# Shifting w1 of experts 3 to 7 on GpSimd with a broadcast row, in place of a TensorE matmul per expert

## The chip, the cores and the metric

One Trainium2 chip, eight cores. Every core runs the same program on its own sequence of 512 tokens by 128 features, with its own copy of all weights. The time is device microseconds of the slowest core. Engines are named as in the profile: PE (TensorE), DVE (VectorE), ACT (ScalarE), POOL (GpSimd), SP (SyncE, which here only issues transfers).

## The reference

Per sequence x (512 x 128), all in float32:

```
ffn(v):  logits = v @ gate_w.T + gate_b        # 8 experts
         gates  = top 2 of softmax(logits), other experts 0
         h_e    = relu(v @ w1[e] + b1[e])      # w1[e] is 128 x 512
         y_e    = h_e @ w2[e] + b2[e]          # w2[e] is 512 x 128
         return sum over e of gates[:, e] * y_e
x = x + 0.5 * ffn(layernorm(x))
x = x + attention(layernorm(x))    # linear attention, second order Taylor features, 8 heads of 16
x = x + 0.5 * ffn(layernorm(x))
```

## The kernel before

Every expert is computed for every token, and the gates weight the results. The kernel keeps activations transposed (features on partitions, tokens along the free dimension). A float32 product is made from three fast products: each operand is split into a rounded high part and a remainder (hi and lo), and hi x hi, hi x lo and lo x hi are summed in PSUM.

**The shift of w1.** A normalised token has features that sum to zero, so feature 127 is minus the sum of the others. The kernel sets feature 127 of the normalised token to the constant 1 and uses w1 with row 127 subtracted from each of rows 0 to 126; row 127 of the weights then holds the bias b1. So every w1[e] has to be shifted (rows 0 to 126 less row 127) before it is split. Before the change this is one float32 matmul per expert, `project_weights(e)`, with the matrix `less_last` (identity with a row of minus ones), from `stage` (where the raw weights land in SBUF) into a PSUM bank that `projected(e)` names. ACT then makes w1h from it (`round_part`, L632), and DVE makes w1l = shifted minus w1h (`split_part`, L1255). For w2 there is no shift: ACT rounds w2h out of `stage`, and POOL makes w2l (L503). The parts of the weights are numbered n = 2e for w1 and n = 2e + 1 for w2 of expert e. All of this is done once, during the first FFN, and both FFNs use the result.

**The order of the work.** The FFN is a loop over units u (32 units and a tail), written out for every engine. A unit is 1536 columns of each of two matmul stages: `mm1(u)` (three products into a z bank), then other matmuls that `misc` places at this unit, then `mm2(u - 3)`. ACT does relu and rounding (`round_h`, hh, L581), DVE makes the remainder (`split_h`, hl, L1128). There are three z banks in the stretch that matters, so `mm1(v)` waits for `split_h(v - 3)` (the semaphore h_lo). Units 4 to 15 are experts 1, 2 and 3 with all 512 tokens; expert 4 begins at unit 16, expert 5 at 18, expert 6 at 20, expert 7 at 22. At the end of an expert's block DVE multiplies y by the gate row (`gate_y(q)`, L1152), and POOL adds it to acc (`add_gated(q)`, L511); for blocks 2 and 3 both are placed at units 12 and 15.

Tables place the preparation of the weights: PROJECT_UNIT for the matmuls of experts 3 to 7 (units 5, 9, 11, 13, 15), HI_UNIT for ACT's rounding and, for w1, DVE's remainder (w1 of experts 3 to 7 at units 6, 10, 12, 14, 16), POOL_LO for POOL's w2l. Each engine's list is strictly in order.

**Transfers.** SP issues the loads in the order of need. The 256 KB parts of experts 2, 3 and 4 come first, then four small attention weights, then experts 5, 6, 7. In the same SP list follow `gate_rows(r)`: it waits for the gates of all tokens (gT_plain, from ACT at unit 7), stores them to DRAM (L411), waits for the store, and loads each expert's gate row broadcast over 128 partitions (L417, 256 KB for a block of all tokens). The first broadcast row is the one that `gate_y(2)` waits for.

Of the kernel before, what the change touches and what calls it, by code (L numbers as in the profile page):

```python
# [32 lines left out]
ALU = mybir.AluOpType  # L33
# [3 lines left out]
P = 128  # L37
# [121 lines left out]
Z_BANK = [z_bank(v) for v in range(2 * UNITS)]  # L159

SCALE_UNITS, JOIN_UNITS, ROUND_UNITS, LO_UNITS = (8, 9, 10, 11, 12, 14, 15), (18, 20, 21), (20, 22, 23), (24, 25)
PROJECT_UNIT = {1: 1, 2: 2, 3: 5, 4: 9, 5: 11, 6: 13, 7: 15}
HI_UNIT = {1: 1, 2: 2, 3: 4, 4: 3, 5: 7, 6: 6, 7: 9, 8: 10, 9: 11, 10: 12, 11: 13, 12: 14, 13: 15, 14: 16, 15: 17}
POOL_LO = {1: 1, 3: 4, 5: 7, 7: 9, 9: 12, 11: 14, 13: 16, 15: 18}

# [16 lines left out]
def macaron(nc, x_d, gamma_d, wq_d, wkv_d, wo_d, gw_d, gb_d, w1_d, b1_d, w2_d, b2_d, out_d):  # L182
    with ExitStack() as ctx:
# [78 lines left out]
        kvs = place("stage", HG, FF).rearrange("p (k f) -> p k f", k=HG)  # L262


        numA, denA = (place("stage", HEADS, NP, DH).rearrange("p (h a e) -> p h a e", h=HEADS, a=NP) for _ in range(2))
        numB, denB = (place("stage", HG, NQ, DH).rearrange("p (k j e) -> p k j e", k=HG, j=NQ) for _ in range(2))
        den, rden, onT = (place("stage", TH) for _ in range(3))
# [35 lines left out]
            ("gam_ready", "attn_scaled", "wu_zeroed", "wu_joined", "wk_step", "attn_rounded", "wkv_ready", "wu_ready"))  # L303
        z_done, h_hi, h_lo = sem("z_done"), sem("h_hi"), sem("h_lo")
        less_last_ready, b1_col_zeroed, b1_col_ready = sem("less_last_ready"), sem("b1_col_zeroed"), sem("b1_col_ready")
        w_projected = [sem(f"w_projected{e}") for e in range(E)]
        gwb_loaded, gb_loaded = sem("gwb_loaded"), sem("gb_loaded")
        b2_loaded, ones_set, b1_full, b1_hi, b1_lo, b1_placed, gw_shifted = (
            sem(n) for n in ("b2_loaded", "ones_set", "b1_full", "b1_hi", "b1_lo", "b1_placed", "gw_shifted"))
# [50 lines left out]
            return z_banks[Z_BANK[v]]  # L360

        def projected(e):
            return (Q_bank, y[:, 1, :], N[:, :], Q_bank, M[:, :], Q_bank, M[:, :], Q_bank)[e]

        def source_of(n):
            return projected(parts[n][1]) if parts[n][0] == 1 else stage[:, n, :]

        def tokens(q):

# [23 lines left out]
        @block.sync  # L393
        def _(sp):
            xs = x_d.rearrange("(p c) d -> p c d", c=TC)
            outs = out_d.rearrange("(p c) d -> p c d", c=TC)

            def load_part(n):
                assert n > 0
                w, e = parts[n]  # L400
                if w == 1:
                    sp.dma_start(stage[:, n, :], w1_d[e, :, :]).then_inc(w_loaded[n], 16)
                else:
                    sp.dma_start(stage[:, n, :].rearrange("p (k d) -> p k d", k=KC),
                                 w2_d[e, :, :].rearrange("(k p) d -> p k d", p=P)).then_inc(w_loaded[n], 16)

            def gate_rows(r):

                t = slice(ROUTES[r][1] * P, ROUTES[r][2] * P)
                sp.wait_ge(gT_plain, r + 1)  # L410
                sp.dma_start(gates_dr[:, t], gTp[QUAD:QUAD + E, t]).then_inc(gates_stored[r], 16)  # L411
                sp.wait_ge(gates_stored[r], 16)
                for q in range(ROWS_FROM[r], ROWS_FROM[r + 1]):
                    if q not in SELECTED:
                        e = ORDER[q][1]
                        need(sp, gy_done, q - ROW_RING + 1)
                        sp.dma_start(gate[:, q % ROW_RING, 0:width(q)],  # L417
                                     gates_dr[e:e + 1, tokens(q)].to_broadcast([P, width(q)])
                                     ).then_inc(row_loaded[q % ROW_RING], 16)

            def store(g):
                sp.wait_ge(res_ready, RES2 + g + 1)
                sp.dma_start(outs[:, chunks(g), :], x[:, chunks(g), :]).then_inc(stored, 16)

            sp.dma_start(x[:, chunks(0), :], xs[:, chunks(0), :]).then_inc(x_loaded[0], 16)
            sp.dma_start(b1c[:, :], b1_d).then_inc(bias_loaded, 16)
            sp.dma_start(x[:, chunks(1), :], xs[:, chunks(1), :]).then_inc(x_loaded[1], 16)
            sp.dma_start(gwf[P - 1:P, :], gb_d.unsqueeze(0)).then_inc(gb_loaded, 16)
            sp.dma_start(gwr[:, :], gw_d).then_inc(router_loaded, 16)
            sp.dma_start(gwb[:, :], gw_d[P - 1:P, :].to_broadcast([P, E])).then_inc(gwb_loaded, 16)  # L430
            sp.dma_start(b2c[:, :], b2_d).then_inc(b2_loaded, 16)
            load_part(2)
            load_part(1)
            load_part(3)
            for e in (2, 3, 4):
                load_part(2 * e)
                load_part(2 * e + 1)
            sp.dma_start(gam[:, :], gamma_d).then_inc(attn_loaded, 16)
            sp.dma_start(wq[:, :, :], wq_d.rearrange("p (h i) -> p h i", h=HEADS)).then_inc(attn_loaded, 16)
            sp.dma_start(wkv[:, :], wkv_d).then_inc(attn_loaded, 16)  # L440
            sp.dma_start(wo[:, :], wo_d).then_inc(wo_loaded, 16)
            for e in (5, 6, 7):
                load_part(2 * e)
                load_part(2 * e + 1)
            gate_rows(0)
            gate_rows(1)
            gate_rows(2)
            store(0)
            store(1)
            sp.wait_ge(stored, 16 * NH)  # L450

        @block.gpsimd
        def _(pool):
# [46 lines left out]
            def split_part(n):  # L500
# [2 lines left out]
                pool.tensor_tensor(part_lo[n][rows], stage[rows, n, :], part_hi[n][rows].bitcast(F32),  # L503
                                   ALU.subtract).then_inc(w_lo[n], 1)

            def add_gated(q):
                if not added(q):
                    return
                pool.wait_ge(gy_done, q + 1)
                need(pool, acc_done, adds_before(q))  # L510
                pool.tensor_tensor(acc[:, tokens(q)], acc[:, tokens(q)], gy[:, q % 2, 0:width(q)],  # L511
                                   ALU.add).then_inc(acc_done, 1)
# [28 lines left out]
            def ffn(f):  # L541
                for u in range(UNITS + LAG + 2):
                    if f == FFN1:
                        for n in range(PARTS):
                            if POOL_LO.get(n) == u:
                                split_part(n)
                        if u == 3:
                            constants()
                        if u in JOIN_UNITS:
                            join_weights(JOIN_UNITS.index(u))  # L550
                        if u in LO_UNITS:
                            attention_lo(LO_UNITS.index(u))
                        if u == 29:
                            inverse_deviation(LN_ATTN)
                    elif u == 6:
                        inverse_deviation(LN2 + 1)
                    for q in range(len(ORDER)):
                        if ffn_of(q) == f and gate_unit(q) == u:
                            add_gated(q)
                    if f == FFN1 and u == 27:  # L560
                        for n in range(PARTS):
                            pool.wait_ge(w_lo[n], 1)
                        pool.memset(phk[:, :, :, FA + FB_ONE + 1:FF], 0.0).then_inc(attn_cst, 1)
                        pool.memset(numA, 0.0).then_inc(attn_cst, 1)
                        pool.memset(denA, 0.0).then_inc(attn_cst, 1)
# [11 lines left out]
        def _(act):  # L577
# [47 lines left out]

            def round_part(n):
                rows = rows_of(n)
                if parts[n][0] == 1:
                    act.wait_ge(w_projected[parts[n][1]], 1)
                else:  # L630
                    act.wait_ge(w_loaded[n], 16)
                act.activation(part_hi[n][rows], source_of(n)[rows, :], ACT.Copy).then_inc(w_hi[n], 1)  # L632
# [126 lines left out]
        def _(pe):  # L759
# [117 lines left out]
            def project_weights(e):  # L877
# [7 lines left out]
                    pe.wait_ge(less_last_ready, 1)  # L885
                elif e == 2:
                    pe.wait_ge(xT_lo, LN1 + 2)
                elif e == 3:
                    pe.wait_ge(w_lo[0], 1)
                elif e == 4:  # L890
                    pe.wait_ge(gT_plain, 1)
                elif e == 5:
                    pe.wait_ge(row_ready, 1)
                elif e > 5:
                    pe.wait_ge(w_lo[2 * (e - 2)], 1)
                pe.wait_ge(w_loaded[2 * e], 16)
                pe.matmul(projected(e), less_last[:, :], stage[:, 2 * e, :],  # L897
                          start=(e != 0), stop=True).then_inc(w_projected[e], 1)

            def gate_rows(i):  # L900

                q = PAIRS[i]
                pe.wait_ge(gT_ready, route_of(q) + 1)
                if i == 0:
                    pe.wait_ge(w_lo[6], 1)
                    pe.wait_ge(pick_ready, 1)
                    pe.matmul(Q_bank, pick[:, ORDER[q][1], :], gTs[:, :], start=True, stop=True).then_inc(row_full, 1)
                else:
# [8 lines left out]
            def centre_weights():  # L917
# [1 line left out]
                pe.wait_ge(wk_step, 2)  # L919
                pe.wait_ge(attn_scaled, 3)  # L920
                pe.wait_ge(centre_ready, 1)
                pe.wait_ge(w_lo[2 * (E - 2)], 1)
                pe.matmul(M[:, 0:KVW], centre[:, :], wkv_f, start=True, stop=True).then_inc(wkv_centred, 1)

            def keys_values(g):
# [2 lines left out]
                                                  (xTh, xTl, (raw_hi, 1), (raw_lo, 1)))  # L928
                if g == 0:
                    pe.wait_ge(wkv_ready, 1)  # L930
                    pe.wait_ge(w_lo[2 * (E - 1)], 1)
                else:
                    pe.wait_ge(kv_copied, HC)
                tok = [slice(g * TH + c * P, g * TH + c * P + P) for c in range(HC)]
# [96 lines left out]

            def misc(f, u):
                if f == FFN1:
                    for e in range(1, E):
                        if PROJECT_UNIT[e] == u:
                            project_weights(e)
                for i, q in enumerate(PAIRS):
# [432 lines left out]
```

## Time and profile before

| | us |
|---|---|
| median of 3 runs | 150.45 (150.04 to 150.96) |
| the profiled execution | 150.34 |
| its span on the slowest core (core 3) | 148.6 |
| spans of the eight cores | 146.4 to 148.6 |
| PE busy | 138.9 (93% of the span) |
| DVE busy | 98.6 (66%) |
| ACT busy | 70.2 (47%) |
| POOL busy | 48.2 (32%) |

The span runs from the first to the last instruction of one core; the 1.7 us between it and the execution's time lie outside. Busy shares are averages over the whole span: the stretch that the change touches is 5 to 45 us, in which the weights are loaded and prepared. A matmul record can be longer than the time between two starts, since matmuls are pipelined; what one costs is read from the chain of work, where each piece is counted up to the next one.

### The profile page before, as it was taken

What the parts mean: (1) busy time and instruction counts of PE and PEld (TensorE: products, weight loads), DVE (VectorE), ACT (ScalarE), POOL (GpSimd) and SP (SyncE); (2) the same over time, 40 slices, a digit from 0 to 9 for tenths busy, and PEclk for the clock granted to TensorE, in tenths of its full rate; (3) what the DMA queues carried; (4) which work ended last, traced back from release to release, by engine and by line L of the source; (5) the groups of instructions that cost most, each with busy time, mean ns of one, the idle gap of its engine ahead of it and who ended that gap; (6) DMA issues with size and microseconds to landing.
All of it is one profiled execution on the core that took longest, in us unless ns stands there. A gap on an engine that the chain in (4) does not pass through costs nothing.

```text
span 148.6 us, 2871 instructions; the slowest of 8 cores (146.4 to 148.6 us)
## 1 busy us (share of the span) xinstructions
PE 138.9 (93%) x1044; PEld 118.7 (80%) x1044; DVE 98.6 (66%) x252; ACT 70.2 (47%) x140; POOL 48.2 (32%) x74
## 2 busy tenths in 40 slices
PE   6599999999999999699869999999799999999992
PEld 6578877677789999699747598689799988888991
DVE  0666797565776866953793754997599665656652
ACT  3126657876764654345645064263434634434400
POOL 4362533336196393316650010000211032033030
PEclk9999999999999999999999999999999999999999
DMA  4598993241011123000000000002000063010002
GB/s 81 132 257 237 220 264 103 86 130 38 0 40 28 39 46 62 24 20 0 0 4 0 4 0 2 4 2 71 0 4 0 21 125 121 24 35 17 18 0 71
DMA packets 10131, 8.65 MB, mean 58 GB/s; under 512 B 1462, under 2 KB 8318, under 8 KB 10118
## 3 DMA queue, kind: packets, MB, share of 16 engines
q1 hardware_dynamic: 9890, 8.19, 21.2%
q10 hardware_dynamic: 228, 0.29, 0.5%
q8 instruction: 8, 0.13, 0.4%
q14 instruction: 5, 0.04, 0.1%
HBM read 8.16 MB, written 0.29 MB: 57 GB/s over the span
## 4 chain that ended last, share of the span: by engine, by line
PE 74%; issue 11%; DVE 7%; DMA 3%; ACT 1%; POOL 1%; SPq 0%; DVEq 0%; POOLq 0%
PE y L762 6%; PE y L763 6%; PE y L761 6%; PE z L782 6%; PE z L787 6%; PE z L783 6%; PE N L761 3%; PE N L762 3%; PE N L763 3%; PE Q L897 3%; DMA b1c<-in_b 3%; PE DEN L787 3%; PE DEN L782 3%; PE DEN L783 3%; PE y L1077 2%
## 5 line engine op out<-in xcount | busy, mean ns | idle before, releaser
L1128 DVE SCALAR_TENSOR_TENSOR hl<-z,hh 128x512 fp32r<-128x512 f32 x46 | 31.6, 688 | 18.8 <-ACT hh L581 18.4
L581 ACT ACTIVATE hh<-z 128x512 fp32r<-128x512 f32 x46 | 27.5, 598 | 34.1 <-PE z L787 33.7
L511 POOL TENSOR_TENSOR acc<-acc,gy 128x256 f32<-128x256 f32 (+1 forms) x18 | 16.7, 929 | 42.6 <-DVE gy L1152 42.6
L761 PE MATMUL y<-hh,w2h 128*128 128x256 f32 (+1 forms) x72 | 24.4, 339 | 0.0
L782 PE MATMUL z<-xTh,w1h 128*128 128x256 f32 (+1 forms) x76 | 22.2, 311 | 0.0
L762 PE MATMUL y<-hl,w2h 128*128 128x256 f32 (+1 forms) x72 | 21.9, 305 | 0.0
L763 PE MATMUL y<-hh,w2l 128*128 128x256 f32 (+1 forms) x72 | 21.9, 304 | 0.0
L783 PE MATMUL z<-xTh,w1l 128*128 128x256 f32 (+1 forms) x76 | 21.6, 302 | 0.0
L787 PE MATMUL z<-xTl,w1h 128*128 128x256 f32 (+1 forms) x76 | 18.1, 303 | 0.0
L1128 DVE SCALAR_TENSOR_TENSOR hl<-DEN,hh 128x512 fp32r<-128x512 f32 x18 | 12.4, 690 | 8.2 <-ACT hh L581 7.9
L581 ACT ACTIVATE hh<-DEN 128x512 fp32r<-128x512 f32 x18 | 10.8, 599 | 11.5 <-PE DEN L787 11.3
L456 POOL TENSOR_TENSOR rstd<-var,mhalf 128x2 f32<-128x2 f32 x6 | 4.2, 706 | 34.6 <-DVE var L1174 30.3
L782 PEld LDWEIGHTS z<-xTh,w1h 128*128 128x128 f32 x76 | 14.3, 188 | 1.4 <-issue 0.6
L503 POOL TENSOR_TENSOR w2l<-stage,w2h 128x512 fp32r<-128x512 f32 x8 | 10.3, 1292 | 15.3 <-ACT w2h L632 15.3
L761 PEld LDWEIGHTS y<-hh,w2h 128*128 128x128 f32 x72 | 13.6, 188 | 1.8 <-issue 0.7
L762 PEld LDWEIGHTS y<-hl,w2h 128*128 128x128 f32 x72 | 13.6, 189 | 1.7 <-issue 1.1
L783 PEld LDWEIGHTS z<-xTh,w1l 128*128 128x128 f32 x76 | 14.3, 188 | 0.7
L763 PEld LDWEIGHTS y<-hh,w2l 128*128 128x128 f32 x72 | 13.5, 188 | 0.7
L787 PEld LDWEIGHTS z<-xTl,w1h 128*128 128x128 f32 x76 | 12.1, 188 | 0.7
L761 PE MATMUL N<-hh,w2h 128*128 128x256 f32 (+1 forms) x32 | 10.8, 337 | 0.0
L762 PE MATMUL N<-hl,w2h 128*128 128x256 f32 (+1 forms) x32 | 9.8, 308 | 0.0
L763 PE MATMUL N<-hh,w2l 128*128 128x256 f32 (+1 forms) x32 | 9.8, 307 | 0.0
(219 smaller groups left out, 284.3 us busy)
## 6 DMA issues: line engine op xcount, KB each, us to landing
stage<-in_w SPq DMA_DIRECT2D x15, 256.0 KB, 7.1
gate<-gates_dr SPq DMA_DIRECT2D x14, 128.0 KB, 2.8
gate<-gates_dr SPq DMA_DIRECT2D x6, 256.0 KB, 3.8
x<-in_x SPq DMA_DIRECT2D x2, 128.0 KB, 3.9
stage<-in_w ACTq DMA_DIRECT2D x1, 256.0 KB, 4.1
out<-x SPq DMA_DIRECT2D x2, 128.0 KB, 1.7
phq<-in_wkv SPq DMA_DIRECT2D x1, 128.0 KB, 5.1
phq<-in_wq SPq DMA_DIRECT2D x1, 64.0 KB, 3.6
```

The source lines that it names most:

```text
L456: pool.tensor_tensor(rstd[:, chunks(o % NH)], var[:, chunks(o % NH)], mhalf[:, :], ALU.pow).then_inc(rstd_ready, 1)
L503: pool.tensor_tensor(part_lo[n][rows], stage[rows, n, :], part_hi[n][rows].bitcast(F32), ALU.subtract).then_inc(w_lo[n], 1)
L511: pool.tensor_tensor(acc[:, tokens(q)], acc[:, tokens(q)], gy[:, q % 2, 0:width(q)], ALU.add).then_inc(acc_done, 1)
L581: act.activation(hh[:, v % RING, :], z_of(v), ACT.Relu).then_inc(h_hi, 1)
L761: pe.matmul(out, a_hi, b_hi, start=start, stop=False)
L762: pe.matmul(out, a_hi, b_lo, start=False, stop=False)
L763: return pe.matmul(out, a_lo, b_hi, start=False, stop=stop)
L782: pe.matmul(out[:, cc * w:(cc + 1) * w], w1h[:, e, col], x_hi, start=(cc == 0), stop=False)
L783: pe.matmul(out[:, cc * w:(cc + 1) * w], w1l[:, e, col], x_hi, start=False, stop=False)
L787: mm = pe.matmul(out[:, cc * w:(cc + 1) * w], w1h[:, e, col], x_lo, start=False, stop=(cc == len(cols) - 1))
L897: pe.matmul(projected(e), less_last[:, :], stage[:, 2 * e, :], start=(e != 0), stop=True).then_inc(w_projected[e], 1)
L1128: dve.scalar_tensor_tensor(hl[:, v % RING, :], z_of(v), 0.0, hh[:, v % RING, :].bitcast(F32), ALU.max, ALU.subtract).then_inc(h_lo, 1)
```

## The change

The matmul stays for experts 0, 1 and 2. For experts 3 to 7, SP issues one more transfer behind the load of w1[e]: row 127 of w1[e], read from DRAM and broadcast to 128 partitions (256 KB in SBUF, in a part of `phq` that is free at this time). POOL waits for both and subtracts the row from rows 0 to 126 in place in `stage` (`shift_weights`, at units 5, 8, 10, 12, 14). ACT and DVE then read `stage` instead of a PSUM bank. Some waits of PE that named the removed matmuls' readers are renamed.

```diff
-PROJECT_UNIT = {1: 1, 2: 2, 3: 5, 4: 9, 5: 11, 6: 13, 7: 15}
+PROJECT_UNIT = {1: 1, 2: 2}
+SHIFTED_FROM = 3
+SHIFT_UNIT = {3: 5, 4: 8, 5: 10, 6: 12, 7: 14}
...
+        wrow = place("phq", E - SHIFTED_FROM, H).rearrange("p (e k) -> p e k", e=E - SHIFTED_FROM)
...
         def projected(e):
-            return (Q_bank, y[:, 1, :], N[:, :], Q_bank, M[:, :], Q_bank, M[:, :], Q_bank)[e]
+            return (Q_bank, y[:, 1, :], N[:, :])[e]
...
-            return projected(parts[n][1]) if parts[n][0] == 1 else stage[:, n, :]
+            return projected(parts[n][1]) if parts[n][0] == 1 and parts[n][1] < SHIFTED_FROM else stage[:, n, :]
...
                     sp.dma_start(stage[:, n, :], w1_d[e, :, :]).then_inc(w_loaded[n], 16)
+                    if e >= SHIFTED_FROM:
+                        sp.dma_start(wrow[:, e - SHIFTED_FROM, :], w1_d[e, P - 1:P, :].to_broadcast([P, H])
+                                     ).then_inc(row_spread[e], 16)
...
+            def shift_weights(e):
+                pool.wait_ge(w_loaded[2 * e], 16)
+                pool.wait_ge(row_spread[e], 16)
+                pool.tensor_tensor(stage[0:P - 1, 2 * e, :], stage[0:P - 1, 2 * e, :], wrow[0:P - 1, e - SHIFTED_FROM, :],
+                                   ALU.subtract).then_inc(w_shifted, 1)
...
                     if f == FFN1:
+                        for e in range(SHIFTED_FROM, E):
+                            if SHIFT_UNIT[e] == u:
+                                shift_weights(e)
                         for n in range(PARTS):
                             if POOL_LO.get(n) == u:
                                 split_part(n)
...
-                if parts[n][0] == 1:
-                    act.wait_ge(w_projected[parts[n][1]], 1)
+                if parts[n][0] == 1 and parts[n][1] >= SHIFTED_FROM:
+                    act.wait_ge(w_shifted, parts[n][1] - SHIFTED_FROM + 1)
+                elif parts[n][0] == 1:
+                    act.wait_ge(w_projected, parts[n][1] + 1)
...
-                elif e == 3:
-                    pe.wait_ge(w_lo[0], 1)
-                elif e == 4:
-                    pe.wait_ge(gT_plain, 1)
-                elif e == 5:
-                    pe.wait_ge(row_ready, 1)
-                elif e > 5:
-                    pe.wait_ge(w_lo[2 * (e - 2)], 1)
```

## Rows read from the trace of the kernel before

**Rows 1.** The page: engines' busy time, DMA share in 40 slices

```profile
PE 138.9 (93%) x1044; PEld 118.7 (80%) x1044; DVE 98.6 (66%) x252; ACT 70.2 (47%) x140; POOL 48.2 (32%) x74
DMA  4598993241011123000000000002000063010002
```

**Rows 2.** Spans of two cores, with the granted TensorE clock

```profile
core 1: 146.6 us, clock 0.996
...
core 3: 148.6 us, clock 1.000
```

**Rows 3.** Chain that ended last, 35 to 41 us: start, us, what

```profile
35.17 0.86 PE M L897 x2
36.03 0.23 PE y L761
...
38.13 0.24 PE z L782
...
38.84 0.86 PE Q L897 x2
...
40.39 0.12 PE z L782
```

**Rows 4.** Timeline of POOL: start, us, instruction, idle before and releaser

```profile
18.92 1.29 POOL L503 TENSOR_TENSOR w2l<-stage,w2h 128x512 fp32r<-128x512 f32 x1 [1.74 <-ACT w2h L632]
...
33.61 1.29 POOL L511 TENSOR_TENSOR acc<-acc,gy 128x512 f32<-128x512 f32 x1 [0.69 <-DVE gy L1152]
```

**Rows 5.** Timeline of ACT, unit 10

```profile
30.15 0.60 ACT L581 ACTIVATE hh<-z 128x512 fp32r<-128x512 f32 x1 [0.79 <-PE z L787]
```

**Rows 6.** Timeline of DVE, units 11, 12, 15 and 16

```profile
32.18 0.69 DVE L1128 SCALAR_TENSOR_TENSOR hl<-DEN,hh 128x512 fp32r<-128x512 f32 x1
32.79 0.74 DVE L1152 SCALAR_TENSOR_TENSOR gy<-N,b2c,gate 128x512 f32<-128x512 f32 x1
...
39.45 0.74 DVE L1152 SCALAR_TENSOR_TENSOR gy<-y,b2c,gate 128x512 f32<-128x512 f32 x1
40.10 0.68 DVE L1128 SCALAR_TENSOR_TENSOR hl<-z,hh 128x512 fp32r<-128x512 f32 x1
...
41.01 0.70 DVE L1392 SCALAR_TENSOR_TENSOR phq<-phq 128x128 f32<-128x128 f32 x1
```

**Rows 7.** Single lines, ns min/median/max: DVE's L1255, L1278, L1279, POOL's L539

```profile
L1255 DVE TENSOR_TENSOR w1l<-M,w1h x2: 680/682/683, 31.4 to 38.8; 127x512 fp32r<-127x512 f32 x2
...
L1278 DVE TENSOR_TENSOR stage<-kv x4: 215/217/818, 67.9 to 77.1; 128x64 f32<-128x64 f32 x4
...
L1279 DVE SCALAR_TENSOR_TENSOR stage<-kv x4: 279/287/895, 68.0 to 77.3; 128x128 f32<-128x128 f32 x4
...
L539 POOL TENSOR_TENSOR stage<-kv x4: 785/1575/1812, 68.9 to 75.6; 128x896 f32<-128x896 f32 x2, 128x336 f32<-128x336 f32 x2
```

**Rows 8.** Timeline of POOL from 74.2 us, in the attention

```profile
74.30 1.35 POOL L539 TENSOR_TENSOR stage<-kv 128x336 f32<-128x336 f32 x1 [0.84 <-ACT kv L667]
```

**Rows 9.** Busy time by stretch: PE, PEld, DVE, ACT, POOL, clock, DMA share, GB/s

```profile
8.00:22.00 14.00, 14.00 (x87) 11.24 (x87) 10.90 (x32) 7.74 (x15) 5.95 (x20) 1.00 0.92 240
...
28.00:30.00 2.00, 2.00 (x9) 1.36 (x8) 0.69 (x1) 1.33 (x3) 1.12 (x1) 1.00 0.68 203
```

**Rows 10.** SP's issues: last weight, gate store, first broadcast gate rows

```profile
17.84 0.95 SPq L404 DMA_DIRECT2D stage<-in_w  x1
25.74 0.30 SPq L411 DMA_DIRECT2D gates_dr<-gTp  x1
27.29 30.33 SPq L417 DMA_DIRECT2D gate<-gates_dr  x10
```

**Rows 11.** Issue at 17.84 us: count, KB each, us from issue to landing

```profile
stage<-in_w SPq DMA_DIRECT2D x1, 256.0 KB, 7.1
```

**Rows 12.** Gate rows: the first alone, then the first two (median)

```profile
gate<-gates_dr SPq DMA_DIRECT2D x1, 256.0 KB, 3.2
...
gate<-gates_dr SPq DMA_DIRECT2D x2, 256.0 KB, 3.7
```

More of the change, by code:

```diff
@@ L305, in macaron @@
         less_last_ready, b1_col_zeroed, b1_col_ready = sem("less_last_ready"), sem("b1_col_zeroed"), sem("b1_col_ready")
-        w_projected = [sem(f"w_projected{e}") for e in range(E)]
+        w_projected = sem("w_projected")
+        row_spread, w_shifted = {e: sem(f"row_spread{e}") for e in range(SHIFTED_FROM, E)}, sem("w_shifted")
         gwb_loaded, gb_loaded = sem("gwb_loaded"), sem("gb_loaded")
@@ L887, in project_weights @@
                     pe.wait_ge(xT_lo, LN1 + 2)
-                elif e == 3:
-                    pe.wait_ge(w_lo[0], 1)
-                elif e == 4:
-                    pe.wait_ge(gT_plain, 1)
-                elif e == 5:
-                    pe.wait_ge(row_ready, 1)
-                elif e > 5:
-                    pe.wait_ge(w_lo[2 * (e - 2)], 1)
                 pe.wait_ge(w_loaded[2 * e], 16)
                 pe.matmul(projected(e), less_last[:, :], stage[:, 2 * e, :],
-                          start=(e != 0), stop=True).then_inc(w_projected[e], 1)
+                          start=(e != 0), stop=True).then_inc(w_projected, 1)
             def gate_rows(i):
@@ L904, in gate_rows @@
                 if i == 0:
-                    pe.wait_ge(w_lo[6], 1)
+                    pe.wait_ge(w_lo[0], 1)
                     pe.wait_ge(pick_ready, 1)
@@ L921, in centre_weights @@
                 pe.wait_ge(centre_ready, 1)
-                pe.wait_ge(w_lo[2 * (E - 2)], 1)
+                pe.wait_ge(gT_plain, 1)
                 pe.matmul(M[:, 0:KVW], centre[:, :], wkv_f, start=True, stop=True).then_inc(wkv_centred, 1)
@@ L930, in keys_values @@
                     pe.wait_ge(wkv_ready, 1)
-                    pe.wait_ge(w_lo[2 * (E - 1)], 1)
+                    pe.wait_ge(row_ready, 1)
                 else:
@@ L1033, in misc @@
                 if f == FFN1:
-                    for e in range(1, E):
+                    for e in range(1, SHIFTED_FROM):
                         if PROJECT_UNIT[e] == u:
```

## The prediction

> **What bounds the kernel now.** I read the page first: PE is busy for 93% of the span, and DMA is near full only in the first sixth of it [rows 1]. Next the cores: core 3 is 2.0 us longer than core 1 at the same clock [rows 2], and since the change alters nothing before its first added transfer, I take core 3, the slowest, as the one to cost. Then the chain of work in order of time: in the stretch of units 13 to 16 it is PE without a hole, one matmul after another [rows 3], and so it looks from about 20 us, just ahead of the first matmul that goes. Each of the removed matmuls stands in it with 0.86 us (two passes). The reader is to see that the piece after it starts exactly when it ends, 35.17 + 0.86 = 36.03, so taking it away moves everything behind it forward. From 36.03 to 38.13 lie an mm2, an mm1 and an mm2, so a stage of a unit is 0.70 us and a unit 1.40 us.
>
> **What is removed.** Five matmuls of this kind: 5 x 0.86 = 4.30 us of PE on the path. The three that stay are unchanged. The clock is at full speed over this stretch and PE never idles in it [rows 9], so I expect no gain or loss from the clock.
>
> **What is added, and where it lies.**
>
> ACT: it rounds the same five parts, from SBUF instead of PSUM. In unit 10 it waited 0.79 us for PE [rows 5], in a pair of units that took PE 2 x 1.40 + 0.86 = 3.66 us; its own work is 2.87 us per pair, and PE will now come every 2.80 us. ACT falls back by some 0.07 us per pair, 0.3 us over the four pairs of units 8 to 15. This is covered: mm1(v + 3) starts 5 stages = 3.5 us after mm1(v) ends, and ACT and DVE need some 0.6 + 0.7 us for it [rows 5, 6]. The cover is 2.2 us.
>
> POOL: five subtractions of 127x512 with two inputs in SBUF. The same size costs 1.29 us as a split and as an add [rows 4], so 5 x 1.29 = 6.45 us. From unit 5 to 18 POOL then has 6 splits, 5 shifts and 2 adds, 13 x 1.29 = 16.8 us. It is free at 18.92 + 1.29 = 20.2 us and PE comes to unit 18 at about 38.9 us (mm1(16) starts at 40.39 - 4.30 = 36.09 [rows 3], and two units more). So POOL keeps up, at about 90% busy. The first shift ends at 21.5 us, about 0.5 us after ACT could use it; that lies within the cover of 2.2 us. Later shifts are placed two units ahead of ACT's use. If that cover were gone, ACT would wait, in order, ahead of round_h, and PE with it.
>
> DVE: it makes w1l for the five experts from `stage` and w1h, both in SBUF, where before one input was in PSUM. No such instruction with both inputs in SBUF was slowed in the stretch before, since they read PSUM: 680 to 683 ns [rows 7]. But elsewhere the trace shows what happens when DVE reads two SBUF inputs beside POOL. L1278 takes 217 ns as a rule and 818 once, L1279 287 and 895 [rows 7], and L1392, of L1279's size, took 0.70 us while POOL worked [rows 6]: waits of 0.60, 0.61 and 0.41 us, 0.54 in the mean. POOL's L539 took 1.35 us instead of 0.785 at the same place [rows 7, 8], so it waits too, 0.57 us. With POOL 90% busy all five w1l will meet it. Bounds: 0 (they fall into gaps) to 1.29 us each; I take 0.54 to 1.29, so 2.7 to 6.45 us of DVE time. The Trainium skill, "SBUF — State Buffer", section "Who interferes with whom", makes it a rule that speaks against this change: a DVE instruction with two SBUF inputs and a GpSimd instruction that reads SBUF exclude each other, and the second blocks until the first is done. By the waits seen DVE would lose 2.7 us, by the worst case of the rule 6.45 us.
>
> What DVE can bear, over units 8 to 15 (11.2 us of PE): 8 split_h at 0.61, 3 w1l at 0.61, 2 gate_y at 0.65 (32.18 to 32.79 and 39.45 to 40.10 between starts [rows 6]) and about 1.9 us of smaller things (the first two gate_y of 256 columns, centring, key sums) make 9.9 us. That leaves 1.3 us, and the cover of 2.2 us.
>
> DMA: five transfers of 256 KB. Before, the queue moved 240 GB/s at a share of 0.92 [rows 9], which makes 1.09 us a row. The nearest rows are the broadcast gate rows: the first landed 3.2 us after its issue, the second, issued 0.5 us later, after 4.2 us (the median of both is 3.7), so 1.5 us apart [rows 12]. The lower bound: between 28 and 30 us gate rows moved at 203 GB/s with a share of 0.68 [rows 9], 299 GB/s if the share were full, so 0.88 us a row. I take 1.09, with 0.88 and 1.5 as bounds. The last weight landed at 17.84 + 7.1 = 24.9 us [rows 10, 11]; it now lands near 24.9 + 5.45 = 30.4 us. Weights themselves have time: row and part of expert 5 come third and land by about 23.5 us, POOL wants them at 28.3; those of expert 7 by 30, wanted at 33.5.
>
> **What is late next.** SP's list goes on with the gates. The gate store went out at 25.74 us and the first row at 27.29 [rows 10], landing at 30.5 [rows 12]; gate_y(2) ran at 32.79 [rows 6], so this was hidden. In the new kernel the store is ready at 25.74 - 0.86 = 24.9 us, but behind a backlog that ends between 29.3 (0.88 a row) and 30.4 us. That a transfer issued behind others waits for them is what the landings show: 7.1 us for the last weight, in the full stretch, 3.2 us for a gate row of the same size in an idle one [rows 11, 12]. With 0.5 us for the store (an estimate, a third of the 1.55 us from its issue to the next one's [rows 10], since its issue is over by then) and 3.2 for the row, the first gate row lands between 33.0 and 34.1 us, about 33.5. DVE wants it at 32.79 - 1.72 = 31.1 us. It stands still, and split_h(12) is queued behind it. mm1(15) wants that at 38.13 - 4 x 0.86 = 34.69 us. From 33.5: gate_y to 34.15, split_h(12) to 34.76: just in time. Then w1l of expert 5 meets POOL's add_gated(2) (34.15 to 35.44) and ends at 36.05, split_h(13) at 36.66, wanted at 36.09: 0.6 us late. split_h(14) ends at 37.3, w1l of expert 6 at 38.5 to 39.3 with its lock, gate_y(3) 0.65 later, split_h(15) at 39.8 to 40.5, wanted at 38.9 us: 0.9 to 1.6 us late. With the gate row early the same list runs 1.4 us sooner and is 0 to 0.2 us late. I take 0.8 us, the middle of 0 and 1.6. The Trainium skill, "DMA: Bandwidth & Descriptors", section "Queues, rings and completion order", says that each DMA engine consumes a ring's descriptors in order; by it the gate store stands behind all five rows and the loss is the 0.8 us taken, while with a store that passes them, in its 1.55 us, the loss would be at most 0.2 us.
>
> **The sum**, against the profiled execution's own 150.34 us (the median of the runs is 150.45, so the same within 0.1): 150.34 - 4.30 + 0.8 = 146.8 us.
>
> **The rivals.**
> - *All hidden* (0.18): the gate row comes early or the locks miss. 150.34 - 4.30 + 0.1 = 146.1 us. For it: 2.2 us of cover. Against it: POOL at 90%.
> - *The gate row is the new wait* (0.13): rows cost 1.3 to 1.5 us each, as the second gate row did. The gate row lands at 24.9 + 5p + 3.7 us for p us a row: 35.1 at 1.3 and 36.1 at 1.5. The loss is that less 33.5, plus 0.9 for the locks behind it: 2.5 to 3.5 us, so 148.5 to 149.5 us. Against it: the rates give 0.88 to 1.09.
> - *DVE becomes the bound* (0.09): each lock costs a whole POOL instruction, 5 x 1.29 = 6.45, less 1.3 spare and 2.2 cover: 2.95 us, so 149.0 us. Against it: no wait seen is over 0.61 us. "Who interferes with whom" of the Trainium skill's "SBUF — State Buffer" is the rule by which this would come.
> - *Slower* (0.08): 128 reads of one DRAM row on each of eight cores are slow, and the gate row comes after it. Break-even is a loss of 4.3 us, so a gate row at 36.9 us and p = 1.66 us. At 2.2 us a row (half the rate of before) it lands at 39.6: a loss of 7.0, 153.0 us. For it: the stretch is already DMA-bound, and its eight cores load at once. Against it: gate rows are such broadcasts and none was that slow.
>
> **How the numbers follow.** The forecast (DVE and the gate row give back 0.3 to 1.7 us, 146.3 to 147.7) has 0.52. A measurement of this kernel tells about 1% (1.5 us) from no change. Faster by over 1%: 0.52 + 0.18 + half of the two middle rivals, 0.11: 0.81. Within 1%: the other half, 0.11. Slower: 0.08. The range of 8 in 10 goes from all hidden to the DVE bound: 146.0 to 149.0 us.
>
> **What would show it.** Right: L897 has 6 records of a pass instead of 16; the chain is PE from 20 to 36 us; DVE's L1255 shows two sizes, 0.68 us and 1.2 us or more; the DMA share stays near full until 29 to 30 us; gate_y(2) waits for a DMA at 33 us; a hole of under 1 us in PE before mm1(16) to mm1(18). Wrong: holes of several us at units 12 to 16, with ACT waiting for POOL's shift or DVE for the gate row; or a hole later than 45 us, where I expect none, since everything behind is relative to PE.

## The result, and the profile after

The changed kernel is slower: 1.0105 of the time before (95% interval 1.0062 to 1.0147). The profiled execution takes 151.93 us, against 150.34 before. The plain median over its five executions is 157.35 us: in three of them two neighbouring cores had spans of 153.7 to 156.4 us at a granted clock of 0.964 to 0.978, and the ratio, like the times and ratios of the runs below, leaves such executions out. The prediction was 146.8 us, 146.0 to 149.0.

The page of the changed kernel (rows 1 of before), the clock added:

```profile
PE 135.9 (91%) x1034; PEld 117.2 (78%) x1034; DVE 102.9 (69%) x252; ACT 69.9 (47%) x140; POOL 55.6 (37%) x79
...
PEclk9999999999699999999999999999999999999999
DMA  5779998717110311010000000004000054010002
```

PE does 3 us less, POOL 7 us more, and DVE 4 us more with the same 252 instructions: it waits inside them. DMA stays near full for two slices longer than in [rows 1]. The slowest core is now another one:

```profile
core 3: 147.8 us, clock 1.000
core 4: 150.2 us, clock 0.989
```

Core 3, the slowest before [rows 2], became 0.8 us faster. Core 4 grew by 3.5 us. The chain that ended last on core 4, in order of time (start, us, what; pieces under 0.1 us left out), no longer is PE alone as in [rows 3]:

```profile
26.32 6.79 DMA gates_dr<-gTp
33.13 3.34 DMA gate<-gates_dr
36.57 0.75 DVE gy L1163
37.32 0.61 DVE hl L1139
37.97 0.50 PE z L801
...
39.14 0.43 PE y L780
```

The gate store takes 6.8 us from its issue to the next issue, where it took 1.55 [rows 10]; the first gate row follows, then gate_y(2), split_h(12), and only then PE. SP's issues (start, us, which), and the landing of the load issued at 24.14 us:

```profile
24.14 2.14 SPq L411 DMA_DIRECT2D stage<-in_w  x1
26.32 1.23 SPq L418 DMA_DIRECT2D gates_dr<-gTp  x1
33.13 25.83 SPq L424 DMA_DIRECT2D gate<-gates_dr  x10
```

```profile
stage<-in_w SPq DMA_DIRECT2D x1, 256.0 KB, 8.8
```

The last weight lands at 24.14 + 8.8 = 32.9 us, and the store is done 0.2 us later. DVE's timeline on core 4, and POOL's below it:

```profile
19.41 1.20 DVE L1241 TENSOR_TENSOR second<-second,rank 128x32 f32<-128x32 f32 x1
...
22.36 1.26 DVE L1260 TENSOR_TENSOR gates_hl<-gates_hl 128x32 fp32r<-128x32 f32 x1
...
30.40 1.64 DVE L1266 TENSOR_TENSOR w1l<-stage,w1h 127x512 fp32r<-127x512 f32 x1
...
36.57 0.75 DVE L1163 SCALAR_TENSOR_TENSOR gy<-N,b2c,gate 128x512 f32<-128x512 f32 x1 [3.93 <-DMA gate<-gates_dr]
37.23 0.68 DVE L1139 SCALAR_TENSOR_TENSOR hl<-z,hh 128x512 fp32r<-128x512 f32 x1
```

```profile
19.28 1.29 POOL L517 TENSOR_TENSOR stage<-stage,phq 127x512 f32<-127x512 f32 x1
22.31 1.26 POOL L510 TENSOR_TENSOR w2l<-stage,w2h 128x512 fp32r<-128x512 f32 x1 [1.75 <-ACT w2h L651]
```

Two routing instructions of 128x32, whose neighbours take 0.2 us, take 1.2 us each: both have two inputs in SBUF, and each began 0.05 to 0.13 us after an instruction of POOL and ended within 0.05 us of its end. The first POOL instruction is the new shift of expert 3; the second is an old split that the first delay has let DVE run into. And DVE stands still for 3.93 us at gate_y(2). What PE sees, by stretch (us, then busy time of PE, PEld, DVE, ACT, POOL, clock, DMA share, GB/s):

```profile
22.00:24.00 2.00, 0.90 (x6) 0.45 (x5) 1.93 (x4) 0.83 (x2) 1.69 (x2) 1.00 0.93 199
...
36.00:38.00 2.00, 0.03 (x1) 0.03 (x1) 1.43 (x3) 0.16 (x1) 0.60 (x1) 1.00 0.62 190
38.00:40.00 2.00, 2.00 (x6) 1.49 (x7) 2.00 (x3) 0.82 (x2) 2.00 (x2) 0.64 0.25 70
40.00:42.00 2.00, 2.00 (x9) 1.90 (x9) 2.00 (x3) 0.95 (x3) 1.61 (x2) 0.51 0.00 0
```

A hole of 1.1 us where the gates are waited for, a second of 2.6 us that begins before 36 us, in which ACT waited 3.0 us for PE, and behind it two stretches of 2 us at a granted clock of 0.64 and 0.51: PE was at the lower of its two levels (1.2 GHz) for most of the first and nearly all of the second.

**A measure for the runs.** The timeline of DVE gives the start of each split_h. From split_h(3) to split_h(31) spans the changed stretch, and it repeats within 0.2 us over the cores of a run in which no gate row is late, so the account is made in it. The late gate row shows in the second column: with the row in time the change makes it 1.26 us (experiment 1).

| | split_h(3) to split_h(31), us | split_h(11) to split_h(12), us |
|---|---|---|
| before, all cores | 46.9 (one 47.0) | 2.3 |
| after, cores 0 to 7 | 45.2, 44.9, 48.9, 46.3, 49.2, 47.9, 49.5, 46.4 | 1.3, 1.5, 6.0, 2.3, 5.3, 3.9, 5.5, 2.4 |

### The profile page after: what moved, and what is told of

Its sections match the earlier page's. It is cut to its first block, busy times and chain, and to the rows that moved or that the text cites. A ratio compares the mean times of both kernels' runs of the same rounds, so it can differ in the third digit from the quotient of the medians.

```text
span 150.2 us, 2861 instructions; the slowest of 8 cores (147.2 to 150.2 us)
## 1 busy us (share of the span) xinstructions
PE 135.9 (91%) x1034; PEld 117.2 (78%) x1034; DVE 102.9 (69%) x252; ACT 69.9 (47%) x140; POOL 55.6 (37%) x79
## 4 chain that ended last, share of the span: by engine, by line
PE 53%; SPq 16%; issue 12%; DVE 8%; DMA 7%; ACT 1%; POOL 1%; DVEq 0%; POOLq 0%
SPq L411 5%; PE y L780 5%; PE y L782 5%; PE y L781 5%; PE z L801 5%; DMA gates_dr<-gTp 5%; PE z L806 4%; PE z L802 4%; SPq L408 4%; SPq L406 4%; PE N L780 3%; PE N L781 2%; PE N L782 2%; DMA gate<-gates_dr 2%; PE DEN L806 2%
## 5 line engine op out<-in xcount | busy, mean ns | idle before, releaser
L801 PE MATMUL z<-xTh,w1h 128*128 128x256 f32 (+1 forms) x76 | 22.9, 319 | 2.6 <-DVE hl L1139 2.6
L780 PE MATMUL y<-hh,w2h 128*128 128x256 f32 (+1 forms) x72 | 23.3, 324 | 0.0
L806 PE MATMUL z<-xTl,w1h 128*128 128x256 f32 (+1 forms) x76 | 18.7, 310 | 0.0
L463 POOL TENSOR_TENSOR rstd<-var,mhalf 128x2 f32<-128x2 f32 x6 | 4.2, 706 | 35.2 <-DVE var L1185 30.5
L510 POOL TENSOR_TENSOR w2l<-stage,w2h 128x512 fp32r<-128x512 f32 x8 | 11.2, 1407 | 9.5 <-ACT w2h L651 9.5
```

The costliest lines, as they stand in the source:

```text
L780: pe.matmul(out, a_hi, b_hi, start=start, stop=False)
L801: pe.matmul(out[:, cc * w:(cc + 1) * w], w1h[:, e, col], x_hi, start=(cc == 0), stop=False)
L806: mm = pe.matmul(out[:, cc * w:(cc + 1) * w], w1h[:, e, col], x_lo, start=False, stop=(cc == len(cols) - 1))
```

## The experiments

**1. Transfers out, shifts in.**

```diff
-                        sp.dma_start(wrow[:, e - SHIFTED_FROM, :], w1_d[e, P - 1:P, :].to_broadcast([P, H])
-                                     ).then_inc(row_spread[e], 16)
...
-                pool.wait_ge(row_spread[e], 16)
-                pool.tensor_tensor(stage[0:P - 1, 2 * e, :], stage[0:P - 1, 2 * e, :], wrow[0:P - 1, e - SHIFTED_FROM, :],
+                pool.tensor_tensor(stage[0:P - 1, 2 * e, :], stage[0:P - 1, 2 * e, :],
+                                   x[0:P - 1, :, :].rearrange("p c d -> p (c d)"),
```

> The changed kernel without its five broadcast transfers; GpSimd subtracts another resident tile of the same size (x), so the values of w1 for experts 3 to 7 are wrong and everything else runs as before. Theory A (the transfers delay the gate rows; the 3 us hole in PE and the half clock behind it follow from that): gate_y(2) waits for no DMA, the hole at 35 to 38 us and the stretch at half clock are gone, and only the 1.1 us hole at 22 to 24 us stays. 150.3 - 4.3 + 1.1 + 0.2 = 147.3 us. Rival B (the loss is the sharing of SBUF between DVE and POOL): the transfers matter little, 150.5 us or more.

Measured: 148.54 us, 0.990 of before (0.986 to 0.994). The wait for the gate row is gone (split_h(11) to (12) is 1.26 us on every core), and so are the long hole and the low clock. So the transfers cost the changed kernel some 3.3 us. But the stretch is 45.2 us, not 43.7: POOL and DVE cost more than the 1.3 us expected.

**2. Transfers and shifts out.**

```diff
-                            if SHIFT_UNIT[e] == u:
-                                shift_weights(e)
+                            pass
...
-                    act.wait_ge(w_shifted, parts[n][1] - SHIFTED_FROM + 1)
+                    act.wait_ge(w_loaded[n], 16)
```

> The changed kernel without transfers and without GpSimd's subtractions: w1 of experts 3 to 7 is used unshifted (that part of the computation is left out). What the removed matmuls alone are worth. If 0.86 us each is right: 150.3 - 4.3 = 146.1 us, with a range of 0.4. If units 5 to 15 have another bound behind PE (ACT, DVE): 147 us or more. The difference to the run without the transfers is the price of POOL's shifts: theory A says 1.1 to 1.3 us, nearly all of it from DVE's small routing instructions that wait for a shift; rival C (shifts are hidden) says under 0.3.

Measured: 145.83 us, 0.972 (0.967 to 0.977). The stretch is 42.6 us on all eight cores: 4.3 us less, five times 0.86. The price of the removed matmuls was right, and no other engine bounds these units behind PE. The shifts on POOL, with what hangs on them, cost 45.2 - 42.6 = 2.6 us. Cut at split_h(7) and split_h(20) on core 1, the pieces are 6.10, 19.02 and 17.47 us here, and 7.59, 19.71 and 17.93 us in experiment 1. So 1.5 us are lost around the routing, 0.7 in the units of the w1l instructions, and 0.45 behind unit 20, where PE's 256-column matmuls followed each other every 0.118 instead of 0.113 us.

**3. The kernel before, plus the five transfers.**

```diff
                     sp.dma_start(stage[:, n, :], w1_d[e, :, :]).then_inc(w_loaded[n], 16)
+                    if e >= 3:
+                        sp.dma_start(wrow[:, e - 3, :], w1_d[e, P - 1:P, :].to_broadcast([P, H])).then_inc(row_spread, 16)
```

> The kernel before, with its eight matmuls, plus the five broadcast transfers, whose data nobody uses. Theory A: the gate store waits behind the loads, the first gate row lands near 36 us as in the changed kernel, DVE stands still at gate_y(2), and PE has a hole before mm1(15), smaller than the changed kernel's 3 us because PE comes there 3.4 us later: 0 us on a core that started late, 1 to 2 us on the others, so 151 to 152 us. Rival D (the gate row is late only because DVE and POOL or PE were early): no wait of DVE for a gate row, 150.4 us.

Measured: 150.49 us from one execution, so without an interval, against 150.24 for the kernel before beside it. The store is late here too: the first gate row is issued at 29.2 to 31.7 us on the eight cores (before: 24.9 to 27.3), and on core 1 split_h(12) starts 4.95 us after split_h(11). Yet the stretch on that core is 47.1 us, 0.2 more than before: with its own matmuls PE comes later, and the cover absorbs the delay. On cores 4 and 7 it is 47.9 us, 1.0 more, and on the other five as before. The whole time does not show this, since the slowest core, 0, started late (split_h(3) at 18.7 us) and lost nothing. So the forecast of 1 to 2 us came true on two cores only, and at its lower end. The transfers alone cost 0 to 1.0 us; they cost up to 4.7 once PE is 3.4 us earlier (6.0 - 1.3 us, core 2 in the table).

**4. The gate store on another queue.** The first three gate rows move with it: EARLY is {2: 9, 3: 11, 4: 11}, the unit of each row's issue, and SP leaves out these four.

```diff
                             copy_gT(0)
+                            act.wait_ge(gT_plain, 1)
+                            act.dma_start(gates_dr[:, :], gTp[QUAD:QUAD + E, :]).then_inc(gates_stored[0], 16)
+                        for q, at in EARLY.items():
+                            if at == u:
+                                act.wait_ge(gates_stored[0], 16)
+                                need(act, gy_done, q - ROW_RING + 1)
+                                act.dma_start(gate[:, q % ROW_RING, 0:width(q)],
...
```

> The changed kernel with the first gate store and the first three gate rows issued from ACT's queue instead of from SP's, behind nothing. All bytes stay. Theory A in its form 'order within one queue': the store does not wait behind the loads, it lands 2 to 3 us after its issue at 25 us, the first gate row lands at 31 to 32 us, the hole and the half clock go: 147.3 to 148 us. Rival E (the DMA engines themselves are full, whatever the queue): the gate row still lands after 34 us and the time stays at 150 us or more.

Measured: 150.7 us, 1.0035 (0.9997 to 1.0073). The timeline of ACT on core 7:

```profile
26.44 0.31 ACTq L731 DMA_DIRECT2D gates_dr<-gTp  x1
...
31.87 0.36 ACTq L736 DMA_DIRECT2D gate<-gates_dr  x1
32.33 0.35 ACT L673 ACTIVATE phq<-phq,gam 128x64 f32<-128x64 f32 x1 [3.09 <-DMA gates_dr<-gTp]
```

With nothing ahead of it in its queue the store still needs 5.4 us, and now ACT stands still for it, 3.1 us here and 0.9 to 3.2 on the other cores. "Order within one queue" falls: the store waits for the engines, not for its queue. The Trainium skill, "DMA: Bandwidth & Descriptors", "Queues, rings and completion order", says that a semaphore update lands only after every earlier write of that DMA engine, across its queues; this row agrees.

**5. Experiment 1, with the shift of expert 3 moved.**

```diff
-SHIFT_UNIT = {3: 5, 4: 8, ...}
+SHIFT_UNIT = {3: 8, 4: 8, ...}
-HI_UNIT = {..., 6: 6, ...}
+HI_UNIT = {..., 6: 8, ...}
...
```

> The kernel without the five transfers (GpSimd subtracts a resident tile, so w1 of experts 3 to 7 has wrong values), with one more edit: the shift of expert 3 moves from unit 5 to unit 8 and its rounding from unit 6 to 8. Theory F (two 0.2 us routing instructions of DVE were held for 1.0 us each behind POOL's shift and the split behind it, and PE waited for the gates): both take 0.2 us again, PE has no hole at 22 to 24 us, and the time falls from 148.5 by 1.1 to 1.5 us to 147.1 us. Rival G (the locks only move: the w1l instructions later meet POOL anyway): under 0.4 us gained, 148.2 us.

Measured: 147.04 us, 0.980 (0.975 to 0.985). DVE's timeline on core 3, the same two instructions:

```profile
20.34 0.19 DVE L1238 TENSOR_TENSOR second<-second,rank 128x32 f32<-128x32 f32 x1
...
22.29 0.19 DVE L1257 TENSOR_TENSOR gates_hl<-gates_hl 128x32 fp32r<-128x32 f32 x1
```

Both are back at 0.19 us, PE is busy for all of 22 to 24 us, and the stretch is 43.7 us: 1.5 less. POOL's work is the same; its place differs, and with it that of ACT's rounding and DVE's w1l of expert 3. In experiment 2 those two stayed at unit 6, the shift was gone, and the two instructions took 0.19 us too. So the shift's place is the cause.

**6. The gates ahead of the last loads.** SP issues the gate store and gate row 2 after expert 5, then expert 6, row 3, expert 7, row 4; the shifts of experts 6 and 7 move to units 13 and 15, and the roundings and the last split of expert 7 one unit back with them.

```diff
-            for e in (5, 6, 7):
-                load_part(2 * e)
-                load_part(2 * e + 1)
-            gate_rows(0)
+            load_part(10)
+            load_part(11)
+            gate_store(0)
+            gate_row(2)
+            for e, q in ((6, 3), (7, 4)):
+                load_part(2 * e)
+                load_part(2 * e + 1)
+                gate_row(q)
+            for q in range(5, ROWS_FROM[1]):
+                gate_row(q)
```

> The changed kernel, all of it computed, but SP issues the first gate store and the first gate row ahead of the loads of experts 6 and 7, and the shifts of experts 6 and 7 move to units 13 and 15. Theory H (the gate store completes when the DMA engines have drained what was issued ahead of it, whatever the queue): six transfers of 256 KB fewer are ahead of it, it completes 2 to 3 us after its issue, the first gate row lands before 31 us, no DVE wait at gate_y(2), and the time is that of the kernel without transfers, 148.5 us, or 0.5 more. Rival I (small stores to DRAM are slow whenever loads run, even behind few): the row lands after 33 us and the time stays at 151 us or above.

Measured: 151.25 us, 1.008 (1.004 to 1.012). SP's issues on core 6, then the landing of the row of expert 7, issued at 28.71 us, and POOL's wait:

```profile
24.42 0.30 SPq L422 DMA_DIRECT2D gates_dr<-gTp  x1
25.89 0.33 SPq L430 DMA_DIRECT2D gate<-gates_dr  x1
```

```profile
phq<-in_w SPq DMA_DIRECT2D x1, 256.0 KB, 12.6
```

```profile
POOL stage L529 <- DMA phq<-in_w: 5.5, 1, 5.5
```

The mechanism held: the store is done after 1.5 us, and rival I falls. The time did not follow. A broadcast row of 256 KB now needs 12.6 us to land, and eight other transfers of its size were issued between 25.9 and 30.2 us. On this core the DMA engines were busy for 0.94, 0.57 and 1.09 of three stretches of 2 us from 32 to 38 us, and moved 115, 102 and 89 GB/s in them; before, at 0.92, they moved 240 [rows 9]. So the engines were busy and moved little, in a stretch with broadcast rows in it, which led to experiment 9.

**7. PE kept busy in the hole.**

```diff
+                    if f == FFN1 and u == 15:
+                        pe.wait_ge(gT_plain, 1)
+                        for _ in range(26):
+                            pe.matmul(M[:, 0:P], filler[:, :], filler[:, :], start=True, stop=True)
                     if u < UNITS:
                         mm1(f * UNITS + u)
```

> The changed kernel with 26 filler matmuls of 128 columns (2.9 us) ahead of mm1(15), into an idle bank, so that PE stays busy through the hole. On the cores with a late gate row the granted clock should stay at full speed. If the half clock cost the 2 us that the chain of work shows, the distance from split_h(12) to split_h(31) on such a core falls from 29.7 us by about 2. If DVE (w1l behind its locks, gate_y, key sums) is the bound in that stretch, it stays at 29.7. On cores without a hole the filler costs up to 2.9 us.

Measured: 155.55 us from one execution. The gate rows were later still here (41.0 us for split_h(12) on core 4), and the 26 matmuls, two passes each, took 5.8 us instead of 2.9, which lengthened the cores with a short hole. So the whole time compares with nothing. The stretch behind the hole does. On core 4, where the matmuls ended as split_h(12) did, the clock stays at full speed:

```profile
36.00:42.00 6.00, 6.00 (x54) 5.93 (x53) 1.66 (x3) 0.80 (x2) 0.83 (x1) 1.00 0.61 131
```

and from split_h(12) to split_h(31) it takes 29.7 us, as in the changed kernel, where PE was at the lower level for most of 4 us, and as on core 0 of experiment 1, where there was no hole (29.7). So the low clock behind the hole cost nothing measurable. What bounds units 12 to 15 instead wasn't tried; by the timeline it is DVE, with its w1l instructions of up to 1.8 us, gate_y(3) and the key sums. The chain of work puts the slow matmuls on its path; the experiment says they were not what counted.

**8. Experiments 5 and 6 together, all computed.** The edits are those of 5 and 6, on the changed kernel.

> Both edits on the changed kernel with all of its computation: gates ahead of the loads of experts 6 and 7, and the shift of expert 3 at unit 8. If both theories hold: 148.5 - 1.4 + 0.3 = 147.4 us, 2% below the kernel before. If only one holds: 148.5 or 149.5 to 151 us.

Measured: 149.65 us, 0.9985 (0.994 to 1.003). By the number that is the case in which only one theory holds. In the profile, which is of an execution of 152.91 us, core 0 waits for no row and has a span of 143.6 us; the others wait for one on POOL or DVE by up to 6.8 us (the row of a shift, core 3), core 1 excepted.

**9. The same bytes from different addresses.**

```diff
-                        sp.dma_start(wrow[:, e - SHIFTED_FROM, :], w1_d[e, P - 1:P, :].to_broadcast([P, H])
+                        sp.dma_start(wrow[:, e - SHIFTED_FROM, :], w1_d[e, :, :]
```

> The changed kernel, but the five added transfers load all of w1[e] a second time (128 different rows of 2 KB) instead of row 127 of it 128 times; bytes, packets, queue and order are the same, and the subtracted values are wrong. Theory J (reading one DRAM row 128 times on eight cores is what makes a row cost 1.4 us and more): the backlog ends near 29.5 us as with rows of 1.1 us, the gate row waits less, 148.5 to 149 us. Rival K (it is the bytes): as the changed kernel, 151.8 us, last weights landing at 30 to 33 us.

Measured: 148.75 us, 0.991 (0.989 to 0.994), that is 3 us less than the changed kernel and only 0.2 more than without any transfer. Core 4 from 8 to 24 us, the changed kernel and this one:

```profile
8.00:24.00 16.00, 13.39 (x89) 11.15 (x89) 13.90 (x35) 9.26 (x18) 9.14 (x23) 1.00 0.95 218
```

```profile
8.00:24.00 16.00, 14.18 (x90) 11.69 (x90) 13.89 (x38) 9.54 (x19) 8.44 (x23) 1.00 0.96 281
```

The engines are as busy, and move 281 instead of 218 GB/s. On five of the eight cores the stretch is that of experiment 1 within 0.2 us; on cores 3, 6 and 7 it is 0.7 to 1.8 us longer, with the row still late there. The last weight lands at 23.8 us before, 31.0 after and 28.1 here (medians over the cores; 23.2 to 24.9, 30.0 to 32.9, 27.3 to 28.9). One broadcast row so costs 1.45 us of backlog in the median and 1.85 on core 4, one plain transfer of the same size 0.86. Theory J holds. That the plain transfers gained by reading bytes already read is left open here; experiment 12 answers it.

**10 and 11. Fewer experts on POOL, all computed.** The matmul and its waits stay for experts up to 5 (experiment 10) or up to 4 (experiment 11).

```diff
-PROJECT_UNIT = {1: 1, 2: 2}
-SHIFTED_FROM = 3
-SHIFT_UNIT = {3: 5, 4: 8, 5: 10, 6: 12, 7: 14}
+PROJECT_UNIT = {1: 1, 2: 2, 3: 5, 4: 9, 5: 11}
+SHIFTED_FROM = 6
+SHIFT_UNIT = {6: 12, 7: 14}
...
```

> All computed; only experts 6 and 7 are shifted on GpSimd, the matmul stays for experts 0 to 5. Removed 2 x 0.86 = 1.7 us of PE. Two rows add 2.2 to 2.9 us of backlog, which then ends at 26 to 27.5 us, and the first gate row lands at 29.5 to 31, before gate_y(2) on every core; no shift meets the routing instructions. If the account of the loss is right: 150.2 - 1.7 + 0.3 = 148.8 us. If any added row transfer costs a stall: 150 us or more.

Measured: 147.96 us, 0.987 (0.981 to 0.993). The stretch is 45.2 us on all eight cores (within 0.1): 1.7 less than before, twice 0.86. Nothing is given back. DVE waits for its first gate row on five cores, by 0.2 to 0.9 us, but the cover absorbs this (split_h(11) to (12) is 2.26 us as before), and no routing instruction is held.

> All computed; experts 5, 6 and 7 on GpSimd. Removed 3 x 0.86 = 2.6 us. Three rows add 3.3 to 4.3 us of backlog, ending at 27 to 29 us; the first gate row lands at 30.5 to 32 us and gate_y(2), wanted at about 30 us, may wait 1 to 2 us, covered by 2 us of slack. 150.2 - 2.6 + 0.5 to 1.0 = 148.1 to 148.6 us; 149.5 or more if the rows cost as much as the slowest core's 1.8 us each.

Measured: 148.64 us from one execution, without an interval. The profile is of another one, of 152.86 us. It has first gate rows issued at 27.6 to 33.7 us on the eight cores, and split_h(12) 2.3 to 8.4 us after split_h(11), so there a third row already cost some cores the cover.

**12. Both causes mended, all computed.** The host lays row 127 out 128 times as an input (a copy), each partition reads its own 2 KB, and the shift of expert 3 is at unit 8.

```diff
-                        sp.dma_start(wrow[:, e - SHIFTED_FROM, :], w1_d[e, P - 1:P, :].to_broadcast([P, H])
+                        sp.dma_start(wrow[:, e - SHIFTED_FROM, :], w1r_d[e, :, :]
```

> All computed, all five experts on GpSimd. The row is laid out 128 times in DRAM as an input, so each partition reads its own 2 KB (same bytes, no shared source address), and the shift of expert 3 is at unit 8 with its rounding. If both causes (one shared DRAM row; two routing instructions behind POOL) are real and add up: 148.75 - 1.45 = 147.3 us, about 1.9% below the kernel before. If the run with plain second loads was fast only because it read bytes already read: backlog as in the changed kernel, 150 us or more.

Measured: 148.5 us, 0.988 (0.982 to 0.994): faster than before, but 1.2 us short. Core 2, whose row came in time, has the stretch of 43.7 us (core 4, in time too, 43.2). On cores 0, 1, 6 and 7 split_h(12) comes 3.0 to 4.0 us after split_h(11) instead of 1.3: the backlog ends at 28.3 us in the median, near the 28.1 of experiment 9 though these bytes are read once only, and with the routing mended PE and DVE arrive 1.5 us sooner and use up the cover. The two gains don't add up.

## Why the prediction was wrong

**What held.** The five matmuls stood on the path with 0.86 us each (experiments 2 and 10: 4.3 and 1.7 us). ACT and POOL kept up: ACT waited for a shift by 0.5 us at a time, 1.0 in all. The order of what is late next was right: backlog, gate store, first gate row, gate_y(2), split_h(12), PE. On core 3, the core that was costed, the last weight landed at 30.5 us and the gate row was issued at 30.7, where 30.4 and 30.9 were forecast.

**How the miss divides.** Forecast were 146.8 us, measured 151.93: 5.1 us. On core 3 the forecast makes a span of 148.6 - 4.3 + 0.8 = 145.1 us, and it measured 147.8. So 2.7 us of the miss arose on the very core that was costed, from the 0.8 us of "I take 0.8 us, the middle of 0 and 1.6": it measured 2.6 us for POOL and DVE (experiments 1 and 2) and 1.0 for the gate row (2.28 - 1.26 us). With a start 0.3 us earlier this makes 3.6 - 0.8 - 0.3 = 2.5 us; the last 0.2 us lie outside the stretch. The other 2.4 us of the miss lie between core 3 and core 4.

**"I take core 3, the slowest, as the one to cost": this step failed.** Core 3 was slowest because it started late (split_h(3) at 18.6 us against 16.3 to 18.0 on the others). Which core does is no property of the core: it is core 1 in the changed kernel's profile, core 0 in that of experiment 1, cores 3 and 7 in that of experiment 2. A core that starts early wants its gate row earlier, and so has less cover. In the changed kernel the slowest core is core 4, which was 1.9 us shorter than core 3 before. Cores 0 and 1, with split_h(3) at 18.8 and 20.2 us, lose 0.2 us at most from the row. The start alone does not decide: cores 2, 4 and 7 start within 0.1 us of each other (17.6 to 17.8 us) and lose 4.7, 4.0 and 1.2 us, as their first gate rows were issued at 32.0, 33.1 and 30.4 us. Why the backlog ends at such different times on the cores stays open.

**The price of a row was mis-sized, except on core 3.** 1.09 us was taken, with 0.88 and 1.5 as bounds; on core 3 it was 1.1 ((30.5 - 24.9) / 5), but 1.45 in the median and 1.85 on core 4. The prediction set against a dearer row that gate rows are such broadcasts too and weren't slow. Of those at most three are under way at once; here five run in a stretch in which eight cores load at full rate. The case that came is the rival "Slower", which was given 0.08: 128 reads of one DRAM row on each of eight cores were slow (experiment 9), and the row cost more on core 4 than its break-even of 1.66 us. The milder rival "the gate row is the new wait" (0.13) had the same chain with rows of 1.3 to 1.5 us, and a time that was passed.

**The lock was costed for the five w1l instructions only.** All instructions of DVE with two SBUF inputs had to be counted. Two routing instructions of 0.2 us were held for 1.0 us each and cost 1.5 us through the gates' transpose on PE (experiments 1 and 5). The w1l instructions themselves took 0.68 to 1.64 us on core 4, a median of 1.09, against 0.68: a wait of 0.4 in the median and 1.0 at most (1.1 on core 0), near the 0.54 that was read from before; the units they stand in lost 0.7 us. One more was held that has only one SBUF input: `centre` from `ident`, a TENSOR_SCALAR of 128x128, took 0.21 us before and in experiment 1, and 1.35 us on six of the eight cores of the changed kernel, beside a split of POOL. The Trainium skill's rule ("SBUF — State Buffer", "Who interferes with whom") is that the second blocks until the first is done; the 1.0 us of waiting on instructions of 0.2 agrees.

**The sum as the runs give it,** on core 4: -4.3 for the matmuls, +2.6 for POOL and DVE, +4.0 for the gate row (5.27 - 1.26 us between split_h(11) and (12)) make +2.3 us; measured 49.2 - 46.9 = 2.3. Core 4 started 0.9 us ahead of the old slowest core (17.75 against 18.64 us at split_h(3)), and 0.15 us come behind the stretch: 2.3 - 0.9 + 0.2 = 1.6 us, the difference of the two spans. The forecast put 0.8 us in the place of 2.6 + 4.0 = 6.6.

"No gain or loss from the clock" missed in what it said of the clock, which did fall behind the hole, though by experiment 7 not in time. The prediction expected no hole later than 45 us. There was none, but 0.45 us were lost there by PE's slower pace in units 20 to 31. That pace (0.118 instead of 0.113 us) shows in experiments 1, 5 and 9 and on seven cores of the changed kernel, not in 2 and 10; no run here tells its cause.

## What to carry to other kernels

Time taken off the bound engine is worth only what the next deadline allows: list the transfers that must have landed by then, and set them against each core's own schedule, not the slowest core's alone: here that one had started late, and had the most slack against a transfer. When work moves to POOL, go through all of DVE's instructions with two inputs in SBUF, small ones on a dependent chain first, and don't take those with one input as safe. And moving less can win more: two experts on POOL gave 1.3%, five lost 1%.

## What the runs showed of the hardware

- A DMA that reads one 2 KB row of DRAM 128 times was slower than one that reads 128 rows, with eight cores loading: 1.45 against 0.86 us of backlog per 256 KB, and 218 against 281 GB/s at the same share of busy engines. In one case (experiment 6, core 6) it took 12.6 us to land. That it is the shared address is supported by experiments 9 and 12 (28.1 and 28.3 us for the end of the backlog, against 31.0); whether the cores' own or the neighbours' reads collide wasn't tried.
- A 16 KB store to DRAM completed after 1.5 us when the loads ahead had landed (before) or were few (experiment 6, core 6), and after 3.6 to 6.8 us behind the full backlog (the cores of the changed kernel); from an otherwise empty queue after 5.4 us (experiment 4, core 7).
- A DVE instruction of 0.2 us with two SBUF inputs took 1.2 us when it met a POOL instruction of 1.29 us; one with a single SBUF input (TENSOR_SCALAR, 128x128) took 1.35 instead of 0.21 us.
- After a hole of 2.6 us PE's clock was granted at 0.64 and 0.51 in the next two stretches of 2 us (38 to 42 us, core 4), and at 1.00 in the one behind; with small matmuls in the hole it stayed at 1.00.
